# Moving the projection steps of the next head pair inside the attention block, and loosening two waits

**Profiler page.** One profiled execution on the slowest core, in us unless ns is written; L12 is line 12 of the kernel. 1 busy time (PEld: TensorE's weight loads), 2 busy tenths in 40 slices (PEclk: granted clock), 3 DMA queues, 4 the chain that ended last, 5 costly groups with the idle time before them and its releaser, 6 DMA issues. The chain is left out here.

```text
span 3819.7 us, 36228 instructions; the slowest of 8 cores (3740.1 to 3819.7 us)
## 1 busy us (share of the span) xinstructions
PE 2779.1 (73%) x12680; PEld 1174.5 (31%) x12680; DVE 1140.9 (30%) x2466; ACT 969.9 (25%) x993; POOL 173.4 (5%) x266
## 2 busy tenths in 40 slices
PE   0355768999999466756666576665646999999996
PEld 0122224444444222212212121222322444444443
DVE  2521103213130434334343343452243313031220
ACT  2200001111010244555454554561120101010110
POOL 0001110000000001001010100001000000000000
PEclk9577889999999687878778787878977999999998
DMA  4279877555454223233241322332205556474555
GB/s 112 35 135 169 171 156 205 146 174 172 140 186 140 32 42 63 39 54 55 47 64 31 56 47 45 63 48 23 26 3 115 168 149 187 144 178 144 168 160 176
DMA packets 207472, 407.86 MB, mean 107 GB/s; under 512 B 59920, under 2 KB 109328, under 8 KB 207136
## 3 DMA queue, kind: packets, MB, share of 16 engines
q1 hardware_dynamic: 96080, 316.24, 28.6%
q0 software_dynamic: 103008, 56.80, 13.7%
q10 hardware_dynamic: 8208, 32.51, 3.0%
HBM read 405.00 MB, written 40.37 MB: 117 GB/s over the span
## 5 line engine op out<-in xcount | busy, mean ns | idle before, releaser
L577 PE MATMUL f_p<-hf,f_wgu 128*128 128x512 bf16 x2560 | 604.8, 391 | 118.1 <-DMA f_wgu<-wu_r 81.9
L654 PE MATMUL f_p<-f_pall,f_wdb 128*128 128x512 bf16 x2560 | 573.7, 387 | 58.5 <-DMA f_wdb<-wd_r 42.8
L1130 ACT ACTIVATE at_pexp<-at_ps,at_ngm 128x1024 bf16<-128x1024 f32 x512 | 531.3, 1114 | 190.1 <-PE at_ps L1099 180.5
L588 PE MATMUL f_p<-hf,f_wgu 128*128 128x512 bf16 x2560 | 578.6, 379 | 0.0
L1151 DVE TENSOR_TENSOR at_pt<-at_pexp,at_e 128x512 bf16<-128x512 bf16 x1024 | 385.8, 420 | 412.7 <-ACT at_pexp L1130 383.1
L608 ACT ACTIVATE f_gs<-f_p 128x1024 bf16<-128x1024 f32 x160 | 163.7, 1023 | 1055.8 <-PE f_p L577 1055.8
L1079 PE MATMUL at_ppr<-at_pt,at_vtm 128*65 128x512 bf16 x1024 | 346.3, 454 | 76.1 <-DVE at_pt L1151 75.7
L577 PEld LDWEIGHTS f_p<-hf,f_wgu 128*128 128x128 bf16 x2560 | 255.4, 100 | 442.4 <-issue 159.8
L654 PEld LDWEIGHTS f_p<-f_pall,f_wdb 128*128 128x128 bf16 x2560 | 253.3, 100 | 378.8 <-issue 92.2
L616 DVE TENSOR_TENSOR f_t<-f_p,f_bc 128x1024 f32<-128x1024 f32 x128 | 156.8, 1225 | 697.6 <-PE f_p L588 697.6
L588 PEld LDWEIGHTS f_p<-hf,f_wgu 128*128 128x128 bf16 x2560 | 250.4, 98 | 302.1
(11 more groups left out here) (107 smaller groups left out, 1406.2 us busy)
## 6 DMA issues: line engine op xcount, KB each, us to landing
f_wgu<-wbf_scr SPq DMA_DIRECT2D x140, 1024.0 KB, 6.0
f_wdb<-wbf_scr SPq DMA_DIRECT2D x140, 512.0 KB, 3.8
f_bc<-comb_scr SPq DMA_DIRECT2D x128, 256.0 KB, 6.6
wbf_scr<-f_wgu SPq DMA_DIRECT2D x20, 1024.0 KB, 7.3
at_e<-etab_scr SPq DMA_DIRECT2D x32, 608.0 KB, 5.1
at_e<-etab_scr ACTq DMA_DIRECT2D x32, 608.0 KB, 5.3
wbf_scr<-f_wdb SPq DMA_DIRECT2D x20, 512.0 KB, 7.2
f_wgu<-wg_r POOLq DMA_DIRECT2D x16, 512.0 KB, 15.3
```

What stands on the lines that cost most here:

```text
L577: pg=pg, tb=tb: h.matmul(pg[:, mc * 512: mc * 512 + 512], wgu[buf][:, c * 256 + mc * 128: c * 256 + mc * 128 + 128], hf[:, c * S + tb * TB ...
L588: pu=pu, tb=tb: h.matmul(pu[:, mc * 512: mc * 512 + 512], wgu[buf][:, 2048 + c * 256 + mc * 128: 2048 + c * 256 + mc * 128 + 128], hf[:, c ...
L654: mc=mc, po=po, col=col, u=u: h.matmul(po[:, col: col + 512], wdb[buf][:, mc * 1024 + dch * 128: mc * 1024 + dch * 128 + 128], p_all[:, u ...
L1130: hh=h_: h.activation(out=pexp[:, (q % 2) * 2048 + half_i * 1024: (q % 2) * 2048 + half_i * 1024 + 1024], in_=p_s[:, half_i * 1024: half_i ...
```

**Starting point.**

| what | value |
|---|---|
| times of the three runs | 3809.31, 4048.76, 4066.42 us |
| the profiled execution: time, span | 3821.26 us, 3819.7 us |
| spans of the 8 cores | 3740.1 to 3819.7 us |
| TensorE matmul busy | 2779.1 us (73%) |
| VectorE busy | 1140.9 us (30%) |
| ScalarE busy | 969.9 us (25%) |
| projection matmuls L907: busy, idle before | 210.1, 80.6 us |
| score matmuls L1099: busy, idle before | 113.6, 94.3 us |
| value matmuls L1079: busy, idle before | 346.3, 76.1 us |
| exponentials L1130: busy, idle before | 531.3, 190.1 us |

**Reference program.**

```python
x = x + 0.5 * ffn(layernorm(x))      # router, top 2 of 16 experts, 2 shared experts
x = x + attn(layernorm(x))
x = x + 0.5 * ffn(layernorm(x))

def attn(x):                          # 16 heads of 64, 2048 tokens
    k, v, q = split(x @ w_in, 3)
    scores = q @ k.T / 8 + bias       # bias depends on head and distance
    out = softmax(scores) @ v
    a, g = split(out @ w_gate + b_gate, 2)
    return a * sigmoid(g)
```

**Patch.** The projection steps leave the start of a block; one is now issued ahead of the scores of `q == 2` and one ahead of those of `q == 3`. The ScalarE wait ahead of the mirroring transfers is for the last scores instead of the last TensorE instruction, and the wait for the last value matmuls of odd steps moves from the first square to the second.

```diff
+                last_score_ev = [None]
@@
-                    ph.wait("scalar", tev())
+                    ph.wait("scalar", last_score_ev[0] or tev())
                     ph.wait("scalar", ev_proj_s)
@@
                     ph.wait("scalar", pvlast[0])
-                    ph.wait("scalar", pvlast[1])
                     sqb = pt
                     ev_sq = [None, None]
                     ev_sq[0] = ph.op("scalar", lambda h, qTb=qTb: h.activation(
                         out=sqb[:, 0:S], in_=qTb[:, :], func=AF.Square),
                         inc="s")
+                    ph.wait("scalar", pvlast[1])
@@
                             par = hgi % 2
-                            if g + 1 < NGRP:
-                                for idx in PSTEPS.get((hl, qg), ()):
-                                    emit_proj_step(g + 1, idx, 1 - par)
@@
+                            pstp = PSTEPS.get((hl, qg), ())
                             for q in range(4):
+                                if g + 1 < NGRP and q >= 2 and len(pstp) > q - 2:
+                                    emit_proj_step(g + 1, pstp[q - 2], 1 - par)
                                 ph.wait("tensor", expAB[0])
@@
                                 ev_sB = tev()
+                                last_score_ev[0] = ev_sB
```

**Outcome.** The kernel now needs 2.6% less time.

| | before | after |
|---|---|---|
| median of 10 runs | 3821.53 us | 3719.37 us |
| lowest run | 3791.19 us | 3704.31 us |
| span of the profiled execution | 3819.7 us | 3704.6 us |

The ratio of the times is 0.9741, with a 95% interval of 0.9711 to 0.9772: 2.6% faster, some 99 us of 3821.5.

The account below looks back on a forecast made before the run. ScalarE was held to lack exponentials while TensorE ran projections at each block's head: 5.35 - 3.78 - 0.4, some 1.2 us for each of 42 blocks, 50 us off 3809.3 us, giving 3760 us, within 3695 to 3825 us.

Parts of the forecast that it names:

- The bound at the block's head: TensorE between a block's last value product and the next scores: ScalarE would get exponentials 5.35 us earlier in each of 42 blocks.
- a group's first step: First projection step of a group, 3.60 us at the lower clock: placed later it may take 1.89, offsetting losses elsewhere.
- The term for the two waits: ScalarE's two changed waits: give nothing; its last-block copy already waits for value products, and VectorE waits 11.48 us for reciprocals.
- the cost of the steps in their new place: Ahead of the third and fourth scores: 3.78 us counted nearly whole, plus about 0.4 us for casts, per block.
- The casts on ScalarE: ScalarE's casts of 0.58 us come between exponentials in the attention blocks, costing about 0.4 us more per block.
- The way to the other side: Inserted steps at the lower clock: 8.36 us replace 5.35 per block, 126 us slower, 3935 us; over 2% slower, chance 0.07.

**Why the prediction was right, and where its sum was off.**

**The main cause** is the place of the projection steps in TensorE's order. At the head of a block they kept the next scores, and so all exponentials, waiting; behind the first scores ScalarE has work while they run. With the steps moved alone the kernel took 3704.6 and 3718.8 us, as with the whole change (median of the comparable runs 3712.2), beside 3810.0 of the kernel before; with the two waits alone the ratio was 1.0018 (0.9981 to 1.0055); and with both steps in a row, but behind the first scores of their block, it was 0.973 (0.9673 to 0.9787), beside 0.9741 (0.9711 to 0.9772) of the change. Among blocks in the same band of granted clock the change saves 1.9 to 2.4 us of 16.4 to 18.8, so a shift of the clock is not the cause.

**The bound at the block's head was right.** The prediction read that 5.35 us of each block pass between the last value product and the next scores, and took this off 42 times, 225 us. With the steps that compute the k, q and v of groups 1 to 7 left out of the changed kernel it took 222 us less than the kernel before (205 to 239), 5.3 us a block. That is a mean: in blocks 2 to 6 it was 17.61 - 12.28 = 5.33 us; at the six group starts with steps, where they ran at the lower clock (3.60 and 3.57 us), 33.9 - 25.5 = 8.4 us. The prediction allowed that a group's first step might get faster in its new place, but gave that nothing in its sum; a group's start and first block together became 3.6 us shorter, where blocks 2 to 6 became 2.2 us shorter.

**The term for the two waits was right.** The change also lets ScalarE issue the mirror transfers and start the squares earlier. The prediction gave this nothing, because VectorE's wait for the broadcast of reciprocals ends later than the squares at a group's start. With the earlier transfers that wait was still 10.71 us in the changed kernel, and the waits alone brought nothing that can be measured.

**The step that failed is the cost of the steps in their new place.** The prediction counted them nearly whole, 3.78 + 0.4 = 4.2 us a block, because TensorE was held to be about as busy as ScalarE ahead of the third and fourth scores; it showed no row for that. Measured against the kernel without the steps, they cost 124 us there, 2.95 us a block, give or take 0.4 by the intervals. That is 42 x 1.2, some 50 us, less than the forecast sum, and the gain was 99 us where 50 were forecast: within these bounds the one term is the whole difference. The rows show where it went. In blocks at a granted clock of 1.00 the step ahead of the third scores adds 1.72 us to the distance from the second scores (2.88 us without, 4.60 with it), the one ahead of the fourth 1.45 (1.80 and 3.25), and the rest of the block becomes 0.20 shorter: 2.97 us for two steps of 1.89. The second step took up waits of 0.22 and 0.61 us for exponentials. In blocks where the clock fell for a part, the cost is higher, 3.5 and 3.7 us (medians of 15.63 and 16.83 us with steps, 12.09 and 13.09 without). The casts on ScalarE cost less than the 0.2 us each that the sum gave them: in two blocks after one another the exponentials start 0.64 us after the scores with a cast between (1536.43 to 1537.07) and 0.55 us without (1553.23 to 1553.78).

**The way to the other side came about in small part.** The prediction feared that both steps of a block would run at the lower clock, 3.6 us each, and delay the exponentials by their whole length and a cast, 8.36 us in all. In blocks 2 to 6 of all cores the step ahead of the third scores took over 3.3 us in 47% of the blocks (a missing record counted in proportion), but the one ahead of the fourth stayed at about 1.89 us, and with the casts the two cost 3.7 us in a typical block of the slowest kind.

The measured median, 3719.4 us, lies in the stated range of 3695 to 3825 us, toward its fast end, and the outcome of over 2% faster had been given a chance of 0.27. The mechanism held; the width of the range covered the mis-sized term.

The Trainium skill has a more general rule (Perfetto Trace Analysis, Optimization Strategy): where the most contended engine changes over time, interleaving the regimes may help. With that rule the trace agrees: a stretch in which TensorE ran steps and ScalarE had only copies to do was laid into one paced by the exchange between TensorE and ScalarE, and 5.3 us a block became 2.95.

**What to carry to other kernels.**

In a loop in which two engines hand work to each other, put independent work of the one behind the instructions that the other waits for, not ahead of them; where exactly behind them made no difference that could be measured on the slowest core here (0.9741 with one step each ahead of the third and fourth scores, 0.973 with both ahead of the second). To price such work, do not count all the waits of a turn as free: without steps TensorE has 3.55 us of waits in a block at a granted clock of 1.00 (1.29, 0.61, 0.22, 0.61, 0.48, 0.34), and yet steps of 3.78 us cost 2.97, because most of the waits stand elsewhere than the steps. Compare the distance between the same instructions with and without the work, at the same clock. A wait that ends early gains nothing while another engine's queue, here VectorE with a wait for a DMA, holds the same next step.

**What the runs showed that was not expected.**

Equal groups of the same kernel ran at different clocks. The busy times of two stretches of the changed kernel, from the first exponential to the last copy of a group: stretch, length, then TensorE, weight loads, VectorE, ScalarE and GpSimd, the granted clock, DMA share and GB/s.

```profile
1514.00:1637.00 123.00, 94.39 (x386) 33.07 (x392) 56.05 (x147) 74.55 (x80) 11.40 (x19) 0.81 0.28 51
1810.00:1920.00 110.00, 82.27 (x386) 30.56 (x392) 56.91 (x147) 73.76 (x80) 11.41 (x19) 0.94 0.31 57
```

The same eight blocks took 123 us at a granted clock of 0.81 and 110 us at 0.94, a difference about as large as what the change saves in a group. In both groups TensorE waits 1.29 and 0.61 us ahead of the second scores of a block; in the one it mostly falls to the lower level (1.2 GHz) behind that, in the other mostly not. What decides this was not tried.

The place of the steps bears on it, though. With both steps in a row ahead of the second scores, 258 of the 280 blocks 2 to 6 of all cores ran at a granted clock of 1.00 throughout, where 119 did with one step each ahead of the third and fourth; the attention stage took 1078 us on the mean of the cores, not 1098. On the slowest core this does not show (0.973 and 0.9741, with intervals of some 0.6% and 0.3% either way). Why the clock holds better in that order stays open.

Cores with equal work differ too: in the profiled execution before, core 0 spanned 3744.5 us and core 3 3819.7 us, and the load of the reciprocals' broadcast landed after a median of 3.7 us on core 0 and 5.3 us on core 3. Why was not tried either.
